# Graph layers with experts: gate, top-2 choice and slot one-hots between the relation products and the last experts

**Profile.** How to read it: one execution, slowest core, us unless ns; L and a number is a source line. 1 busy time by engine, 2 the same in 40 slices (tenths; PEclk the granted TensorE clock), 3 DMA queues, 4 the chain that set the end, 5 groups by cost and what they waited for, 6 DMA issues and landing times.

```text
span 2255.4 us, 27635 instructions
## 1 busy us (share of the span) xinstructions
PE 1703.3 (76%) x7580; PEld 1165.5 (52%) x7580; DVE 994.3 (44%) x2243; ACT 451.4 (20%) x994; POOL 1299.7 (58%) x1287
## 2 busy tenths in 40 slices
PE   1635798999999005997058988888855599999996
PEld 1435565777877002443023333333325488888885
DVE  8966798211111827452046666666665411111110
ACT  1444552222221001221000000000002132333331
POOL 0257783777777757777757777777730133333332
PEclk9856998999999557999566566665555699999998
DMA  7310000122221063742043333333352476666664
GB/s 179 115 37 7 3 4 15 39 67 43 62 55 40 13 192 104 245 157 69 2 146 105 105 105 105 105 105 105 105 114 65 141 196 194 193 195 191 192 192 131
DMA packets 196711, 239.01 MB, mean 106 GB/s; under 512 B 61181, under 2 KB 157122, under 8 KB 196194
## 3 DMA queue, kind: packets, MB, share of 16 engines
q1 hardware_dynamic: 127730, 146.29, 20.3%
q0 software_dynamic: 55792, 78.77, 15.5%
q10 hardware_dynamic: 13120, 13.11, 1.7%
HBM read 168.74 MB, written 68.19 MB: 105 GB/s over the span
## 4 chain that ended last, share of the span: by engine, by line
POOL 34%; PE 30%; issue 14%; DVE 12%; DMA 7%; ACT 1%; DVEq 0%; SPq 0%; POOLq 0%; ACTq 0%
POOL arena L635 11%; POOL rec_c L601 11%; POOL pay L617 11%; PE psum L1175 10%; PE psum L1187 10%; DMA arena<-tab_rel,arena 5%; PE psum L1141 2%; PE psum L960 2%; DVE arena L1542 1%; POOL arena L623 1%; PE psum L1068 1%; PE psum L1006 1%; DVE got L1296 1%; PE psum L1165 1%; DVE arena L1260 1%
## 5 line engine op out<-in xcount | busy, mean ns | idle before, releaser
L1141 PE MATMUL psum<-arena,hot 128*128 128x256 f32 x832 | 437.6, 637 | 173.4 <-DMA arena<-tab_rel,arena 157.4
L601 POOL DMA_INDIRECT rec_c<-arena x392 | 415.2, 1059 | 119.5 <-issue 119.5
L635 POOL DMA_INDIRECT arena<-tab_rel,arena x416 | 393.3, 946 | 142.3 <-issue 96.3
L1141 PEld LDWEIGHTS psum<-arena,hot 128*128 128x128 f32 x832 | 191.0, 284 | 420.1 <-issue 150.1
L617 POOL DMA_INDIRECT pay<-tab_src,src_sorted x256 | 243.3, 950 | 108.4 <-issue 77.7
L657 POOL DMA_INDIRECT acc_out<-arena,slot_ids x64 | 101.9, 1592 | 282.3 <-DVE arena L1902 185.1
L1588 DVE TENSOR_SCALAR hot<-psum,arena 128x128 f32<-128x128 f32 x416 | 170.1, 410 | 185.8 <-PE psum L1141 177.9
L1175 PE MATMUL psum<-arena 128*128 128x256 f32 x1024 | 228.0, 382 | 0.8 <-ACT arena L886 0.8
L1187 PE MATMUL psum<-arena 128*128 128x256 f32 x1024 | 226.3, 380 | 0.0
L1175 PEld LDWEIGHTS psum<-arena 128*128 128x128 f32 x1024 | 196.1, 192 | 27.6 <-ACT arena L886 1.2
L1187 PEld LDWEIGHTS psum<-arena 128*128 128x128 f32 x1024 | 192.5, 190 | 24.5
(11 more groups left out here) (372 smaller groups left out, 1825.2 us busy)
## 6 DMA issues: line engine op xcount, KB each, us to landing
arena<-in_L_ffn_W SPq DMA_DIRECT2D x64, 1024.0 KB, 5.4
tab_rel<-arena SPq DMA_DIRECT2D x104, 256.0 KB, 2.3
tab_y<-arena ACTq DMA_DIRECT2D x20, 640.0 KB, 3.4
arena<-tab_y SPq DMA_DIRECT2D x20, 640.0 KB, 8.8
arena<-tab_rel,arena POOLq DMA_INDIRECT x416, 2.8
rec_c<-arena POOLq DMA_INDIRECT x392, 2.1
arena<-in_L_ffn_W SPq DMA_DIRECT2D x8, 512.0 KB, 5.5
pay<-tab_src,src_sorted POOLq DMA_INDIRECT x256, 2.4
```

The source lines that it names most:

```text
L601: pool.indirect_dma_start(rec_c, bass.IndirectOffsetOnAxis(ap=pk[:, c, 3:4].bitcast(I32), axis=0), pk[:, c, :], None).then_inc(slot, 16)
L635: pool.indirect_dma_start(rel_rows[:, j % 16, :], None, tab_rel, bass.IndirectOffsetOnAxis(ap=index_rel[:, j:j + 1], axis=0)).then_inc(slo ...
L1141: pe.matmul(ps[q % 4][:, 0:D], hot[:, q % 4, :], rel_rows[:, w * 8 + q, :], start=True, stop=True).then_inc(s("rel_spread"), 1)
```

**Old kernel.**

| what | value |
|---|---|
| median of three runs | 2258.27 us |
| the profiled execution, its span | 2257.17 us, 2255.4 us |
| PE, VectorE, ScalarE, GpSimd busy | 76%, 44%, 20%, 58% of the span |
| ReLU-add of all tiles starts | 1671.91 us |
| first transpose for the gate | 1691.27 us |
| last gate values copied, VectorE goes on | 1723.01 us |
| counting products on TensorE start | 1737.71 us |
| experts of the tiles known, places begin | 1745.37 us |
| one-hots begin, last one-hot product starts | 1749.91 us, 1770.95 us |
| first gather of tokens, first token transposed | 1773.64 us, 1777.63 us |
| granted TensorE clock, 1691 to 1722 and 1750 to 1772 us | 0.50, 0.50 |
| granted TensorE clock, 1780 to 1800 us | 0.93 |

**Computes.**

```python
# layer 3: relations
transformed = jnp.einsum('ni,rio->rno', h, weight)            # h = layernorm(x)
msg = transformed[edge_type, edge_src] * norm[:, None]
x = x + jax.nn.relu(jax.ops.segment_sum(msg, edge_dst, num_segments=N))
# layer 4: 8 experts, two for each token; xf = layernorm(x)
gate_logits = xf @ Wg + bg                                    # (3125, 8)
top_w, top_i = jax.lax.top_k(gate_logits, 2)
top_w = jax.nn.softmax(top_w, axis=-1)
w_dense = jnp.sum(jax.nn.one_hot(top_i, E) * top_w[..., None], axis=1)
for e in range(E):
    h = jax.nn.gelu(xf @ W1[e] + b1[e], approximate=False)
    out = out + w_dense[:, e:e + 1] * (h @ W2[e] + b2[e])
x = x + out
```

**Patch.** The ReLU-add is done in five groups of tiles, each with its own signal. The gate's transposes read the raw rows of `X`; mean and deviation are brought in after the product, with the column sums of the gate's weights. The two choices come from two maxima, each with a tie rule, and the counting product waits only for the choice; the softmax follows it. The slot one-hots are built in 16-bit floats, four slots side by side, in three groups instead of five.

```diff
-            sp.wait_ge(s("x_final"), 1)
+            sp.wait_ge(s("x_final"), GROUPS)
...
-            act.activation(gates[:, :, 0:E1], gates[:, :, 0:E1], ACT.Exp).then_inc(s("answered"), 1)
+            act.activation(tmpn[:], tmpn[:], ACT.Exp).then_inc(s("answered"), 1)
...
-                    pe.wait_ge(s(f"xn_{k}"), t + 1)
+                    if k == "gate":
+                        pe.wait_ge(s("x_final"), min(t // BIG_TILES, GROUPS - 1) + 1)
+                    else:
+                        pe.wait_ge(s(f"xn_{k}"), t + 1)
...
-                    row = tok_rows[:, t, :] if k == "gate" else xn[:, u, :]
+                    row = X[:, t, :] if k == "gate" else xn[:, u, :]
...
+            pe.wait_ge(s("x_final"), 1)
+            for kt in range(KT):
+                mm = pe.matmul(ps[4][:, 0:E1], ones_f[:], wgate_sb[:, kt, :], start=(kt == 0), stop=(kt == KT - 1))
+            mm.then_inc(s("gate_sums"), 1)
             tiles("gate", wgate_sb)
...
-                pe.wait_ge(s("slot_hots"), n // 10 + 1)
-                mm = pe.matmul(ps[2][:, 0:2 * UNITS], lane_hot[:, n, :], id_parts[:, n].rearrange("p k u -> p (k u)"),
+                if n in (0, 16, 32):
+                    pe.wait_ge(s("slot_hots"), n // 16 + 1)
+                mm = pe.matmul(ps[2][:, 0:2 * UNITS], lane_hot[:, n // 4, :, n % 4], id_parts[:, n // 4, :, n % 4],
                                start=(n == 0), stop=(n == NB * 2 - 1))
...
-                if m == 1:
-                    for c in range(2):
-                        ch(tsc(ranked[:, :, c, :], r, float(c), None, ALU.is_equal))
...
-            ch(dve.scalar_tensor_tensor(out=X[:, 0:NT, :], in0=agg_c, scalar=0.0, in1=X[:, 0:NT, :], op0=ALU.max, op1=ALU.add))
-            dve.sem_inc(s("x_final"), 1)
+            for g in range(GROUPS):
+                lo, hi = score_group(g)[0], score_group(g)[-1] + 1
+                dve.scalar_tensor_tensor(out=X[:, lo:hi, :], in0=agg_c[:, lo:hi, :], scalar=0.0, in1=X[:, lo:hi, :], op0=ALU.max, op1=ALU.add).then_inc(s("x_final"), 1)
+            dve.wait_ge(s("x_final"), GROUPS)
             layer_norm("gate")
...
+            ch(dve.scalar_tensor_tensor(out=shift[:], in0=mean[:], scalar=-1.0, in1=rstd[:], op0=ALU.mult, op1=ALU.mult))
+            dve.wait_ge(s("gate_sums"), 1)
+            ch(tt(gate_bias[:], per_token(shift), per_expert(ps[4][:, 0:E1]), ALU.mult))
+            ch(tt(gate_bias[:], gate_bias[:], per_expert(bgate_b[:]), ALU.add))
             dve.wait_ge(s("gate_copied"), NT)
-            ch(tt(gates[:], gates[:], bgate_b[:].unsqueeze(1).to_broadcast([P, NT, E1]), ALU.add))
-            top2(1, E1, lower1)
-            g, r = gates[:, :, 0:E1], gx[:, :, 0:E1]
-            ch(tt(r, r, here[:].unsqueeze(2).to_broadcast([P, NT, E1]), ALU.mult))
-            ch(dve.tensor_copy(chosen_b[:], r))
+            ch(tt(gates[:], gates[:], per_token(rstd), ALU.mult))
+            ch(tt(gates[:], gates[:], gate_bias[:], ALU.add))
+
+            def pick_first(values, best, c):
+                ch(red(best[:], values, AX.X, ALU.max))
+                ch(tt(at_top, values, per_token(best), ALU.is_equal))
+                ch(tt(at_top, at_top, per_expert(first_e[:]), ALU.mult))
+                ch(red(here_top[:], at_top, AX.X, ALU.max))
+                ch(tt(ranked[:, :, c, :], at_top, per_token(here_top), ALU.is_equal))
+            here_top = var
+            pick_first(gates[:], gy, 0)
+            ch(dve.scalar_tensor_tensor(out=rest, in0=ranked[:, :, 0, :], scalar=-BIG, in1=gates[:], op0=ALU.mult, op1=ALU.add))
+            pick_first(rest, tmpn, 1)
+            ch(tt(gx[:], ranked[:, :, 0, :], ranked[:, :, 1, :], ALU.add))
+            ch(tt(chosen_b[:], gx[:], per_token(here), ALU.mult))
             dve.sem_inc(s("chosen_ready"), 1)
+            ch(tt(tmpn[:], tmpn[:], gy[:], ALU.subtract))
+            dve.sem_inc(s("asked"), 1)
+            dve.wait_ge(s("answered"), ASKS["top_exp1"])
+            ch(tsc(gy[:], tmpn[:], 1.0, None, ALU.add))
+            ch(dve.reciprocal(gy[:], gy[:]))
+            ch(tt(tmpn[:], tmpn[:], gy[:], ALU.mult))
+            ch(tt(gates[:], ranked[:, :, 0, :], per_token(gy), ALU.mult))
+            ch(tt(rest, ranked[:, :, 1, :], per_token(tmpn), ALU.mult))
+            ch(tt(gates[:], gates[:], rest, ALU.add))
+            dve.sem_inc(s("gates_ready1"), 1)
             dve.wait_ge(s("token_counts"), 1)
...
-            for e in range(E1):
-                ch(dve.scalar_tensor_tensor(out=bf2[0:1, 0:MT], in0=iota_tile[0:1, 0:MT], scalar=bend[0:1, e:e + 1], in1=bf2[0:1, 0:MT],
-                                            op0=ALU.is_ge, op1=ALU.add))
+            ended = bf2[0:1, MT:MT + MT * E1].rearrange("p (j e) -> p j e", e=E1)
+            ch(tt(ended, iota_tile[0:1, 0:MT].unsqueeze(2).to_broadcast([1, MT, E1]), bend[0:1, :].unsqueeze(1).to_broadcast([1, MT, E1]), ALU.is_ge))
+            ch(red(bf2[0:1, 0:MT], ended, AX.X, ALU.add))
...
-            for c in range(2):
-                ch(tt(pairs[:, :, 0:E1], ranked[:, :, c, :], chosen[:], ALU.mult))
-                ch(red(gy[:], pairs[:, :, 0:E1], AX.X, ALU.add))
...
+            ch(tt(place_of.rearrange("p (t c) e -> p t c e", c=2), ranked, chosen[:].unsqueeze(2).to_broadcast([P, NT, 2, E1]), ALU.mult))
+            ch(red(slot_unit[:].rearrange("p t c -> p (t c)"), place_of, AX.X, ALU.add))
...
-            for g in range(GROUPS):
-                lo, hi = g * 10, g * 10 + 10
-                ch(tt(lane_hot[:, lo:hi, :], lanes[:, lo:hi].unsqueeze(2).to_broadcast([P, 10, P]),
-                      iota_row[:].unsqueeze(1).to_broadcast([P, 10, P]), ALU.is_equal))
-                ch(tt(unit_hot[:, lo:hi, :], units[:, lo:hi].unsqueeze(2).to_broadcast([P, 10, UNITS]),
-                      iota_row[:, 0:UNITS].unsqueeze(1).to_broadcast([P, 10, UNITS]), ALU.is_equal))
-                ch(tt(id_parts[:, lo:hi, 0, :].rearrange("p (t c) u -> p t c u", c=2), unit_hot[:, lo:hi, :].rearrange("p (t c) u -> p t c u", c=2),
-                      id_high[:, g * 5:g * 5 + 5].unsqueeze(2).unsqueeze(3).to_broadcast([P, 5, 2, UNITS]), ALU.mult))
-                ch(tt(id_parts[:, lo:hi, 1, :], unit_hot[:, lo:hi, :], id_low[:, lo:hi].unsqueeze(2).to_broadcast([P, 10, UNITS]), ALU.mult))
+            for lo, hi in ((0, 4), (4, 8), (8, QUADS)):
+                n = hi - lo
+
+                def numbers(v, width):
+                    return v[:, lo * 4:hi * 4].rearrange("p (h r) -> p h r", r=4).unsqueeze(2).to_broadcast([P, n, width, 4])
+                uh = unit_hot[:, lo:hi]
+                ch(tt(uh, numbers(unit_h, UNITS), iota_quad[:, 0:UNITS, :].unsqueeze(1).to_broadcast([P, n, UNITS, 4]), ALU.is_equal))
+                ch(tt(id_parts[:, lo:hi, 0:UNITS, :], uh, numbers(id_high[:].rearrange("p t c -> p (t c)"), UNITS), ALU.mult))
+                ch(tt(id_parts[:, lo:hi, UNITS:2 * UNITS, :], uh, numbers(id_low, UNITS), ALU.mult))
+                ch(tt(lane_hot[:, lo:hi], numbers(lane_h, P), iota_quad[:, 0:P, :].unsqueeze(1).to_broadcast([P, n, P, 4]), ALU.is_equal))
                 dve.sem_inc(s("slot_hots"), 1)
```

More of the change, by code:

```diff
@@ L92, in graph_layers @@
         lower0 = sb("lower0", [P, E0, E0])
-        lower1 = sb("lower1", [P, E1, E1])
+        first_e = sb("first_e", [P, E1])
+        gate_bias = sb("gate_bias", [P, NT, E1])
+        unit_h = sb("unit_h", [P, NT * 2], F16)
+        lane_h = sb("lane_h", [P, NT * 2], F16)
+        id_low = sb("id_low", [P, NT * 2], F16)
         xn = sb("xn", [P, 2, D])
@@ L106, in graph_layers @@
         slot_unit = sb("slot_unit", [P, NT, 2])
-        id_high = sb("id_high", [P, NB])
+        id_high = sb("id_high", [P, NT, 2], F16)
         slot_ids = sb("slot_ids", [P, 2 * MT], I32)
@@ L293, in graph_layers @@
         PAIR0 = 16384
-        ranked = part(PAIR0 + 2 * NT * E1 * E1, NT, 2, E1)
-        pairs = part(PAIR0, NT, E1 * E1)
-        pairs2 = part(PAIR0 + NT * E1 * E1, NT, E1 * E1)
+        ranked = part(PAIR0, NT, 2, E1)
+        at_top = part(PAIR0 + NT * 2 * E1, NT, E1)
+        rest = part(PAIR0 + NT * 3 * E1, NT, E1)
+        place_of = part(PAIR0 + NT * 4 * E1, NT * 2, E1)
         half = KT * F1 * P
@@ L313, in graph_layers @@
         UNITS = 2 * MT
[L314 to L317, removed]
+        QUADS = NT * 2 // 4
+        unit_hot = pay[:].rearrange("p c r -> p (c r)").bitcast(F16)[:, 0:QUADS * UNITS * 4].rearrange("p (h u r) -> p h u r", u=UNITS, r=4)
+        lane_hot = part(PAIR0, QUADS, P * 4, dt=F16).rearrange("p h (l r) -> p h l r", r=4)
+        id_parts = part(PAIR0 + QUADS * P * 2, QUADS, 2 * UNITS * 4, dt=F16).rearrange("p h (u r) -> p h u r", r=4)
+        assert 2 * UNITS == P and PAIR0 + QUADS * P * 4 <= ARENA and NT % 2 == 0 and 4 * QUADS == 2 * NT
         block = ctx.enter_context(nc.Block())
@@ L571, in _ @@
             ch(pool.iota(node_id[:], [[P, NT]], base=0, channel_multiplier=1, allow_small_or_imprecise_dtypes=True))
[L572 to L575, removed]
```

(52 more changed lines are left out.)

**Outcome.** Run time went down by 0.88%.

| | before | after |
|---|---|---|
| median, four runs each | 2257.98 us | 2238.25 us (2237.11 to 2238.88) |
| ratio, 95% interval | | 0.9912 [0.9895, 0.9929] |
| span of the profiled execution | 2255.4 us | 2237.1 us |

The kernel became 19.7 us faster. The stretch itself, from the start of the ReLU-add to the first transpose of expert tokens, went from 105.7 us (1671.91 to 1777.63) to 86.1 us (1672.16 to 1758.27).

The account below looks back on a forecast made before the run. From final ReLU-add to first expert token, VectorE or its hand-overs were taken to end nearly every step; the expert stage is PE-bound. Gains 1.2 + 6.4 + 1.6 + 1.9 + 10.0 - 0.9 = 20.2 us gave 2238 us, range 2233 to 2244.

Parts of the forecast that it names:

- One-hots: Slot one-hots before the first expert token: 16-bit quads in three groups take 11.0 us instead of 21.0, gain 10.0 us.
- Choice: Gates copied to VectorE's scans, 15.3 us: about 15 small operations plus softmax replace five all-pairs operations, gain 6.4 us.
- Experts and places: After the choice: eight small comparisons become two operations, gain 1.6 us; per-rank place arithmetic is merged, gain 1.9 us.
- Gate loop: After the ReLU-add: raw rows transposed before the square root is requested, start 1.2 us earlier, pace stays 1.17 us a tile.
- Products behind the last group of one-hots: Behind the last one-hot group: 18 matmuls replace ten that took 1.25 us, loss 0.9 us.
- PE's clock: Expert stage: earlier start changes the clock's rise, some 60 us run at half clock, about 2268 us; slower given chance 0.02.

**Why the prediction was right.**

The forecast was 2238 us; the kernel takes 2238.25. The main cause of the 19.7 us saved is that VectorE's chain between the gate values and the slot numbers became shorter by 19.2 us (6.37 + 1.43 + 1.65 + 9.76) and that all of it lies on the path to the first expert product.

- **One-hots, forecast 10.0, measured 9.8 us.** The forecast took the price of 16-bit quads, one-hots of four slots interleaved so that four different slot numbers lie side by side on the inner axis, from another stage of the kernel before, which used the same form: 0.69 us for 1024 elements and 1.22 for 2048. The new operations took 692 and 1225 ns, the products by `mult` as well as the comparisons. With the four number vectors in 32 bit, and again with 16 bit but without quads, the one-hots took 19.95 us and the kernel 2248.3 and 2247.65 us: the gain needs 16-bit operands and neighbouring elements of each of them together. Three groups in place of five, with 16-bit numbers but without quads, gave only 1.1 us (21.04 to 19.95). Put alone into the kernel before, the one-hots brought the first expert token 8.7 us earlier and the kernel from 2258.86 to 2249.25 us.
- **Choice, forecast 6.4, measured 6.37 us.** The forecast exchanged five all-pairs operations for about fifteen small ones, with the softmax behind them. Five operations over 1,664 elements at 1.89 us and six small ones did give way to fifteen over 208 at 0.37 to 0.38. With all pairs and the old place of the softmax put back, the step took 15.66 us in place of 8.90 and the kernel 2245.19 us.
- **Experts and places, forecast 1.6 and 1.9, measured 1.43 and 1.65 us.** Right in kind, a little high: the two operations that replace eight small comparisons took 0.41 us each on a single partition, and the two merged operations over 416 elements 0.59 us each. No run put these back alone.
- **Gate loop, forecast 1.2, measured 1.49 us.** The mechanism that was named, raw rows transposed before the square root is asked for, is right, and so is that the pace stays at PE's 1.17 us a tile. What the forecast read correctly but did not say outright is why so little comes of it: ScalarE's program still has the square root ahead of the first copy, and the transposed rows waited 15.59 us for that copy. With the square root moved behind the 13th tile's copies the loop started 15 us earlier and the kernel took 2222.8 us, 15.5 us less. That is more than any one term of the forecast, and the change made it possible without taking it.
- **Products behind the last group of one-hots, forecast -0.9, measured -1.1 us** to the first expert token. Eighteen products took 2.28 us in place of ten in 1.25.
- **PE's clock, not in the sum.** The forecast named a changed rise of PE's clock as the strongest way to a slower kernel: 60 us of expert products at half the clock, 2268 us. Counted from the first expert token the rise came 1.6 us later and cost 0.8 us in the first 32 expert products. The mechanism was real, but nothing in the profile before gave the 60 us: the granted clock was already at 0.93 on average from 1780 to 1800 us.

The errors are small and partly cancel: stretch 19.6 for 20.2, then 0.8 lost to the clock, 18.8 us, beside 18.3 between the profiled spans and 19.7 between the medians. That the median lies within 0.3 us of the forecast is partly luck: the profiled executions alone give 1.9 us less than the 20.2 forecast, and the median of the kernel before moved by 0.9 us from one set of runs to another. That a saved microsecond here is a microsecond at the end was assumed in the forecast and is shown, to about a microsecond, by the runs with one part changed: 8.7 us at the first token were 9.6 in the median with the one-hots alone, 6.8 us in the choice were 6.9, and 15.7 us in the gate loop 15.5.

**What to carry to other kernels.**

In a chain in which each step needs the one before, starting times subtract cleanly: price each new operation from a row of the same form elsewhere in the same trace, and add. When work is moved ahead of a wait, look at every engine it passes through, not at the one that issues it first: one instruction in program order ahead of the loop kept 15 us here. For 16-bit one-hots on VectorE lay several slots side by side, so that the repeated number is not on the inner axis, and keep every operand in 16 bit. Four slots side by side is the only number tried here.

**What was not expected of the hardware.**

The same 32 products at the head of the expert stage took 8.82 us before, 9.62 after, 9.15 with the square root moved, 9.28 with the one-hots alone, 9.58 with all pairs, 10.17 with 32-bit numbers and 10.16 without quads. In all of them PE had been idle some 5.5 us before the first token; it starts at a granted clock of 0.50, 1.2 GHz, and rises to 2.4 GHz between 5.25 us (before) and 7.97 us (32-bit numbers) behind the first token's transpose. From the gate values on, the kernel with the square root moved is the same as the changed kernel, and both took 36.50 us from there to the first token:

```profile
1743.11 1.11 PE L1192 MATMUL psum<-ident,arena 128*128 128x128 f32 x4 [5.50 <-DMA arena<-tab_tok,slot_ids]
1744.98 9.15 PE L1202 MATMUL psum<-arena 128*128 128x256 f32 x32 [0.76 <-ACT arena L905]
```

Yet its 32 products took 0.47 us less than those of the changed kernel. So half a microsecond of difference between two versions need not come from the work that was edited. Whether the whole spread of 1.35 us is of that kind stays open: each version was profiled once, and the two with slow one-hots, 32-bit numbers and no quads, rose at almost the same distance, 7.97 and 7.96 us. The Trainium skill, "TensorE: Matmul & The Clock Gate", section "What's actually happening", says that the moment of the rise depends on where the first product falls in an observation that runs freely of the kernel, and that it varies by 500 ns either way. No run here shows that cause, and the rises of these seven kernels lie 2.7 us apart.

Reading every fourth column in the one-hot products cost little at a granted clock of 0.50: 18 products in 2.28 us, against 2.10 for 18 with contiguous columns in the kernel without quads:

```profile
1758.67 2.10 PE L1169 MATMUL psum<-arena 128*128 128x128 f16 x18 [5.66 <-DVEq L1918]
```
